# Routed experts of a two-layer mixture model: where TensorE turns activations and reads expert numbers

### Which function is being tuned?

```python
s = sigmoid(x_flat @ router_w.T + t_bias_flat)
_, topk_idx = top_k(s + router_bias, 2)                 # 2 of 8 experts for each token
H = gelu(einsum('nd,ehd->enh', x_flat, rw1), approximate=False)   # 512 -> 256
O = einsum('enh,edh->end', H, rw2)                                # 256 -> 512
routed_out = einsum('end,ne->nd', O, combine)
out = (shared_out + routed_out) / 3
```

### What does the change do?

In each turn of the loop TensorE ran: read the expert number, first product of tile j-2, turn x of tile j-1, second product of tile j-3, turn h of tile j-2. It now runs: first product of tile j-2, second product of tile j-3, turn h of tile j-2, turn x of tile j. The number of the tile two further on is read inside the second product, behind its first three matmuls; each tile keeps its own register. ScalarE splits off the high part of x ahead of the gelu, not behind it.

```diff
--- before.py
+++ after.py
@@ -1035,7 +1035,7 @@
                     act.wait_ge(S["shifted"], 1)
                     act.activation(v[:, 1], v[:, 0], ACT.Exp, accum_out=c[:, 1:2]).then_inc(S["prob_e"], 1)
 
-            straight(RT, [(2, gelu), (1, x_hi_), (3, o_copy), (2, h_hi), (0, late_hi), (3, wo_hi), (0, choose)])
+            straight(RT, [(1, x_hi_), (2, gelu), (3, o_copy), (2, h_hi), (0, late_hi), (3, wo_hi), (0, choose)])
 
         @block.vector
         def _(dve):
@@ -1178,13 +1178,10 @@
             CHOSEN = {20: "turned_read", 22: "nav_gelu", 24: "logits_read", 28: "key_read"}
 
             def find_weights(i):
-                now["up"] = i if i < ER else pe.value_load(slots[0:1, i:i + 1], min_val=0, max_val=ER - 1)
-
-            def keep_weights(i):
-                now["down"] = now["up"]
-
-            def weights(name, layer, part, c):
-                return w[:, bass.ds(now[name], 1), layer, part, c].rearrange("p o n -> p (o n)")
+                now[i] = i if i < ER else pe.value_load(slots[0:1, i:i + 1], min_val=0, max_val=ER - 1)
+
+            def weights(i, layer, part, c):
+                return w[:, bass.ds(now[i], 1), layer, part, c].rearrange("p o n -> p (o n)")
 
             def turn_x(i):
                 pe.wait_ge(E[f"tile_in{i % NI}"], i // NI * 16 + 16)
@@ -1201,7 +1198,7 @@
                 for k in range(DC):
                     c = slice(k * HR, (k + 1) * HR)
                     mm = product(pe, h_ps[i % 2][:], (x_hi[:, i % 2, k], x_lo[:, i % 2, k]),
-                                 (weights("up", 0, 0, c), weights("up", 0, 1, c)), k == 0, k == DC - 1)
+                                 (weights(i, 0, 0, c), weights(i, 0, 1, c)), k == 0, k == DC - 1)
                 mm.then_inc(S["mm1"], 1)
 
             def turn_h(i):
@@ -1221,7 +1218,9 @@
                 for k in range(RC):
                     c = slice(k * D, (k + 1) * D)
                     mm = product(pe, o_ps[i % 2][:], (ht_hi[:, i % 2, k], ht_lo[:, i % 2, k]),
-                                 (weights("down", 1, 0, c), weights("down", 1, 1, c)), k == 0, k == RC - 1)
+                                 (weights(i, 1, 0, c), weights(i, 1, 1, c)), k == 0, k == RC - 1)
+                    if k == 0 and i + 2 < RT:
+                        find_weights(i + 2)
                 mm.then_inc(S["mm2"], 1)
 
             def choose(i):
@@ -1245,7 +1244,9 @@
                     pe.wait_ge(S["key"], 1)
                     pe.transpose(key_ps, c[:, 5:6], ident[0:NB, 0:NB]).then_inc(S["key_turned"], 1)
 
-            straight(RT, [(2, find_weights), (2, up), (1, turn_x), (3, down), (2, keep_weights), (2, turn_h), (0, choose)])
+            for i in range(2):
+                find_weights(i)
+            straight(RT, [(2, up), (3, down), (2, turn_h), (0, turn_x), (0, choose)])
```

### What did one profiled run look like?

One profiled execution on the slowest core, in us unless ns is written; L12 is line 12 of the kernel. 1 busy time (PEld: TensorE's weight loads), 2 busy tenths in 40 slices (PEclk: granted clock), 3 DMA queues, 4 the chain that ended last, 5 costly groups with the idle time before them and its releaser, 6 DMA issues. The chain is left out here.

```text
span 2532.0 us, 40874 instructions
## 1 busy us (share of the span) xinstructions
PE 2469.7 (98%) x12551; PEld 2054.9 (81%) x12553; DVE 1146.2 (45%) x1762; ACT 902.8 (36%) x1453; POOL 550.4 (22%) x492
## 2 busy tenths in 40 slices
PE   8999999999999799999999989999999999999999
PEld 4778888887888688888888869899978888888877
DVE  5555455325343243343443346676653333333356
ACT  2233333225555322222222235666652222222234
POOL 1100000002222166657666510000001111111100
PEclk9999999999999899999999999999999999999999
DMA  7698898316466533364345256656641110110025
GB/s 284 210 332 306 301 320 317 129 62 235 146 206 238 176 108 115 113 241 124 110 126 179 90 198 234 241 217 238 233 147 55 33 33 26 33 30 28 25 96 186
DMA packets 134658, 413.07 MB, mean 163 GB/s; under 512 B 30146, under 2 KB 32642, under 8 KB 117936
## 3 DMA queue, kind: packets, MB, share of 16 engines
q1 hardware_dynamic: 107488, 317.61, 35.7%
q0 software_dynamic: 18736, 60.80, 8.0%
q10 hardware_dynamic: 8352, 33.60, 3.5%
HBM read 558.71 MB, written 144.80 MB: 278 GB/s over the span
## 5 line engine op out<-in xcount | busy, mean ns | idle before, releaser
L99 PE MATMUL s_g<-wx_hi,s_x_hi 128*128 128x512 f32 x512 | 203.4, 397 | 2.3 <-DVE s_x_lo L2153 1.6
L101 PE MATMUL s_g<-wx_hi,s_x_lo 128*128 128x512 f32 x512 | 200.2, 391 | 0.0
L100 PE MATMUL s_g<-wx_lo,s_x_hi 128*128 128x512 f32 x512 | 199.5, 390 | 0.0
L1866 DVE TENSOR_TENSOR s_w_lo<-s_w_raw,s_w_hi 128x1024 fp32r<-128x1024 f32 x124 | 146.4, 1221 | 75.6 <-ACT s_w_hi L1795 74.1
L99 PE MATMUL s_g<-s_u,s_c_hi 128*128 128x512 f32 x384 | 152.8, 398 | 1.6 <-PEq L1682 1.6
L101 PE MATMUL s_g<-s_u,s_c_lo 128*128 128x512 f32 x384 | 149.9, 390 | 0.0
L100 PE MATMUL s_g<-s_u,s_c_hi 128*128 128x512 f32 x384 | 149.5, 389 | 0.0
L99 PE MATMUL s_h_ps<-s_x_hi,s_w_hi 128*128 128x256 f32 x512 | 145.6, 284 | 1.5 <-DVE s_x_lo L1891 1.5
L100 PE MATMUL s_h_ps<-s_x_lo,s_w_hi 128*128 128x256 f32 x512 | 145.5, 284 | 0.0
L101 PE MATMUL s_h_ps<-s_x_hi,s_w_lo 128*128 128x256 f32 x512 | 145.4, 284 | 0.0
L2052 POOL DMA_INDIRECT s_y<-mid_hash_out,first_rec x32 | 31.7, 989 | 480.8 <-DMA mid_hash_out<-s_o 395.8
(11 more groups left out here) (371 smaller groups left out, 6860.6 us busy)
## 6 DMA issues: line engine op xcount, KB each, us to landing
s_half<-mid_w ACTq DMA_DIRECT2D x124, 2048.0 KB
s_w_raw<-in_w SPq DMA_DIRECT2D x64, 512.0 KB, 6.1
mid_w<-s_x_grp SPq DMA_DIRECT2D x32, 1024.0 KB, 5.3
mid_w<-s_pool_b SPq DMA_DIRECT2D x32, 1024.0 KB, 4.9
s_half<-mid_w SPq DMA_DIRECT2D x32, 1024.0 KB
s_w_raw<-in_w1h SPq DMA_DIRECT2D x16, 2048.0 KB, 7.4
s_w_raw<-in_w2h SPq DMA_DIRECT2D x16, 2048.0 KB, 7.4
mid_routed<-s_o_sb SPq DMA_DIRECT2D x72, 256.0 KB, 2.5
```

The source lines that it names most:

```text
L99: pe.matmul(out, a_hi, w_hi, start=first, stop=False, skip_group_check=True)
L100: pe.matmul(out, a_hi, w_lo, start=False, stop=False, skip_group_check=True)
L101: return pe.matmul(out, a_lo, w_hi, start=False, stop=last, skip_group_check=True)
L1866: dve.tensor_tensor(lo[:, c], raw[:, c], hi[:, c], ALU.subtract).then_inc(S[name + "_lo"], 1)
```

### How long did it take before?

| | before |
|---|---|
| time, median of 3 runs | 2531.3 us (2529.49 to 2533.8) |
| profiled execution: its time / its span | 2533.68 us / 2532.0 us |
| TensorE matmul busy over the span | 2469.7 us (98%) |
| VectorE / ScalarE / GpSimd busy | 1146.2 / 902.8 / 550.4 us |
| granted TensorE clock, mean | 0.992 |
| routed stage, 584 to 852 us: TensorE / VectorE / ScalarE busy | 261.93 / 102.38 / 144.38 us |
| the same, granted clock | 0.98 (0.57 in 584 to 596 us, 1.00 from 596 us on) |

### Faster or slower?

Change in run time: -0.2%.

| | before | after |
|---|---|---|
| time, median of 16 runs each | 2530.72 us (2527.34 to 2535.11) | 2526.72 us (2522.12 to 2531.67) |
| span of the profiled execution | 2532.0 us | 2525.4 us |
| last matmul of the stage ahead | 581.73 us | 579.24 us |
| from there to the first product of the ninth tile | 37.35 us | 33.20 us |
| from there to the first product of the 72nd tile | 234.17 us | 234.59 us |

The ratio after to before is 0.998, 95% interval 0.9973 to 0.9986: faster, by 4.0 us between the medians and about 5 us by the ratio. Of the 6.6 us between the two traces, 2.5 us arose in the stage ahead, which the change doesn't touch; its end lies anywhere from 579.24 to 584.93 us in the eight traces of this case, so those 2.5 us are scatter. The stage that was changed gained 4.15 us in its first eight tiles and nothing in the 63 steps behind them.

A forecast was written before the change was run, and what follows sets the result against it. The prediction took the routed stage, behind its first tiles, to be bound by TensorE's matmuls, with only time between them to win. It summed 11.5 + 2 = 13.5 us off 2531.3, or 2518 us, range 2510 to 2530.

The forecast's parts named there:

- the gap ahead of the first product: Routed stage, before each first product: reading the expert number shows as about 0.18 us, 0.58 us against 0.40 with a constant.
- The 11.5 us of the sum: Routed stage: the read's 0.18 us in each of 64 tiles, expected to be won by hiding the read.
- the read hides in the second product: Second product: with matmuls of 0.23 us ahead of it, the moved read should hide nearly whole.
- The rival that was named: Second product: the read drains the queue, costing 0.3 us instead of 0.18, about 2537 us; chance of slower 0.07.
- Early first products: Early tiles: x turned a product earlier removes most of 4.5 us of waits for its low part, say 2 us.
- Six transposes in one run: Turns of h and x on TensorE: one run should cost the same as four and two; given nothing.
- The gain in this stage passes through to the end: Stage behind the routed one: it starts with a gather waiting for the last routed store, so the gain passes through.
- No new wait for the low part of h: Second product: low part of h still wanted one x turn and one first product after h is turned; no new wait.

### Why was the prediction wrong?

The forecast was 2518 us, 13.5 us off. Measured were 2526.72 us against 2530.72, ratio 0.998 (0.9973 to 0.9986). The direction was right; the time lay inside the range only near its slow end, and the gain was less than half of the forecast one, because two large effects nearly cancelled.

**Main cause.** In the kernel before, nearly every tile's first product waited for the low part of x. It started 0.14 or 0.15 us behind the end of that operation in 55 of the last 60 tiles. Turning x a tile earlier and splitting it ahead of the gelu takes that wait out: alone, with the expert number read where it was and x still turned between the products, it gave 2521.82 us against 2533.07 (ratio 0.9956, 0.9942 to 0.997), and the 63 steps from the ninth tile to the last took 223.71 us against 234.17. The change does this, and then gives it back: the read, put behind the first three matmuls of the second product, opens a gap there. Against the kernel with constant expert numbers the second products are longer by 14.0 us over 64 tiles, 0.22 us each. With the new order kept and only the read put back ahead of the first product, the kernel took 2520.89 us (ratio 0.995, 0.9936 to 0.9963) and those 63 steps 222.75 us instead of 234.59. What is left of the change is the first eight tiles, 37.35 to 33.20 us.

**The step that failed first: what the gap ahead of the first product was.** The prediction put 0.18 us a tile down to reading the expert number, since the weight load was idle with nothing but issue to wait for. It took the 0.40 us of a tile with a constant expert as the price without a read. The gap was the wait for x. The low part of x had ended 0.14 us before the start, and the view named issue. The reads stand in the same trace as instructions of TensorE's sequencer: in 63 of 64 tiles the read, with the two short instructions that follow it, was over before the low part of x was, by 0.7 us in most. The price without a read came from a tile that was bound by the same wait (low part of x until 604.36 us, product at 604.41 us). Both prices came from single tiles, too: from the start of the two transposes to the second matmul of the product it is 0.58 us in the tile that was read, but 0.48 to 0.51 us in 48 of the 64 tiles with a read, and anywhere from 0.34 to 0.73 us in the third to eighth tiles, which have constants. With x early and the read in its old place the same stretch takes 0.34 us in most tiles. Once x is early, the read there costs little: 2520.89 us with it, 2520.05 us with constants in place of all the reads, and 222.75 against 220.84 us for the 63 steps, 0.9 us of this in two tiles where the gelu had ended late. While x was late, a tile with a constant expert started 0.05 us behind x and one with a register 0.14 us; these 0.09 us aren't the read either, as the distance stayed 0.14 us or more with the read moved away into the second product. What stands there in a tile with a register is one more sequencer instruction, 0.05 us long, between the end of x and the weight load (at 769.6 us in one such tile), and none in a tile with a constant. The 11.5 us of the sum had about the right size by accident, under the wrong name, and so the forecast kept it for the wrong half of the change. The early x, which the prediction priced at 2 us, was worth 12.7 us between the traces when it came alone: 10.5 us in the 63 steps and 2.2 us in the first eight tiles. The old order with only the read moved took 2534.8 us against 2533.07 (ratio 1.0005, 0.9996 to 1.0014), when by the prediction's reading it should have won nearly all of the 11.5 us.

**The step that failed second: the read hides in the second product.** It was argued that three matmuls of 0.23 us, 0.69 us, cover more than two transposes do. The runs agree with another measure: how long ago the last wait that was met late had lifted. By it, a read behind the wait for the low part of h begins only when that is over, and that is 0.55 us ahead of the second product. With the 0.69 us the read has 1.24 us until the matmul behind it is due, and 1.0 us until that matmul's weight load is. In the trace the read starts 0.29 us after the low part of h in most tiles and takes 0.54 us, the two instructions that follow it take 0.28 us, and in the 54 tiles with a gap that weight load starts 1.20 to 1.90 us after the low part of h, mostly 1.26 to 1.36 us (800.80 to 802.10 us, 1.30 us, in one of them). The length of the read counts as well: in the four tiles in which it took 0.30 to 0.32 us the weight load came within 1.09 us and the gap is 0.03 us or less, and in the seven in which it took 0.84 us or more the gap is 0.50 to 0.78 us. Ahead of the first product, ahead of the wait or inside the first product the reads took 0.30 us in the median. The five tiles of the kernel after in which h was ready 0.82 us or more ahead (0.82, 0.85, 0.90, 1.10 and 1.44 us) show no gap at all. Moved up by three matmuls and ahead of that wait, the same read cost next to nothing, 2517.93 us against 2533.12 (ratio 0.9944, 0.9923 to 0.9964). Placed behind the first three matmuls of the first product, where the last late wait (the gelu) lies 1.37 us before the product in most tiles, it cost little, 2519.58 us (ratio 0.9944, 0.9925 to 0.9962), and most of the 3.4 us that the first products lost against those with constants fell on five tiles in which a late wait lay nearer than that. So neither a number of queued matmuls nor the middle of a product explains the gap: a late start and a long read do.

The Trainium skill, page Perfetto Trace Analysis, section Sequencer Loop, says that an engine's sequencer puts engine instructions into a queue and executes control instructions itself. The trace agrees: in one tile the read runs on the sequencer from 801.1 to 801.6 us while the matmuls ahead of it start at 801.35, 801.58 and 801.81 us, 0.23 us apart, and only those behind it are late.

**The rival that was named.** The prediction's way to the slow side was a read that costs more inside the second product than ahead of the first, at 0.3 us against 0.18 us. The direction was right: the read itself took 0.54 us there instead of 0.30 us. The sizes were 0.22 us of gap against next to none, and since the early x paid for it the kernel did not get slower.

**Early first products.** The 2 us for an earlier x were meant for these; they gained 4.15 us between the traces. The first product of the second tile waited for x until 591.82 us before, on one that started at 586.62; after, the two start 4.03 us apart instead of 5.20. The granted clock in 584 to 596 us was 0.57 before and 0.86 after. In both kernels it fell to 0.50, which is 1.2 GHz, after TensorE had been idle about 2.5 us at the head of the stage; it was back at 1.00, 2.4 GHz, by the third tile before and by the second after. Matmuls of 256 columns started 0.21 us apart at the low level and 0.12 us at the high one, in both traces. How much of the 4.15 us is clock and how much is the wait was not separated. With x early but still between the products the eight tiles took 35.11 us, and the clock in the window was 0.72.

**What was right.** Six transposes in one run are worth almost nothing: with the read ahead of the first product in both, the 63 steps took 222.75 us with one run of six and 223.71 us with four and two. The gain in this stage passes through to the end: from the 72nd tile's first product to the end the traces differ by 0.38 us. No new wait for the low part of h arose either: it is ready 0.54 us ahead of the second product in most tiles, 0.64 us before.

**What stays open.** Why the read takes 0.54 us behind the first three matmuls of the second product and 0.30 us elsewhere wasn't tested. Nor was it for single long reads: in five successive tiles of the kernel after they took 0.84 to 1.14 us, at a DMA share of 0.92 to 1.01 (740 to 760 us). The kernel before had four in a row there, of 0.67 to 1.16 us, hidden by the wait for x; the kernel with the read ahead of the wait had one of 0.76 us and otherwise 0.30 to 0.42 us at the same DMA share. Nor was it tested which half of the early x is needed, the earlier turn on TensorE or the earlier place of its high part on ScalarE: they were only moved together.

### What carries over to other kernels?

When an engine idles on "issue" just ahead of an instruction that has a wait, compare its start with the end of what it waits for over many tiles: a short distance that stays the same (here 0.14 us in 55 of 60 tiles) is the wait, whatever the view calls it, and one tile is not enough to tell. Only then price what stands beside it. Look up the instruction that is blamed, too: the reads stood in the trace, over long before. A register read belongs ahead of a wait that is met late, not behind it, and a gap is only worth closing while no other chain of the same tile ends last; closing that chain makes the gap dear.

### What was not expected of the hardware?

A matmul that needed nothing from the register read was held up by it, by 0.22 us on average, up to 0.78 us, though its own operands had long been there. The read was also longer in that place, 0.54 us against 0.30 us. And a gap inside one product disappeared wholly in a wait for x later in the tile: 5.3 us of such gaps cost nothing in the old order, while 14.0 us of them cost about 12 us in the new one.
